# Wide attention: ScalarE copies a tile's heads ahead of the next tile's two value parts, and the second tile's tokens ahead of the first exponentials

### What does this kernel compute?

```python
def _L1_attn_ref(x, Wq, Wkv, Wo, bo, rel_emb):      # h, d = 16, 64
    ...
    q = (x @ Wq).reshape(b, n, h, d).transpose(0, 2, 1, 3)
    kv = x @ Wkv
    k, v = jnp.split(kv, 2, axis=-1)
    ...
    dots = jnp.einsum('bhid,bhjd->bhij', q, k) * scale
    dots = dots + _rel_bias(rel_emb, n)[None]
    attn = jax.nn.softmax(dots, axis=-1)
    out = jnp.einsum('bhij,bhjd->bhid', attn, v)
    out = out.transpose(0, 2, 1, 3).reshape(b, n, h * d)
    return out @ Wo + bo
...
x = x + _L1_attn_ref(_layernorm(x, axis=-1), L1_attn_Wq, L1_attn_Wkv, L1_attn_Wo, L1_attn_bo, L1_attn_rel_emb)
```

### Which lines change?

In ScalarE's program the copy of tile 1's transposed tokens moves ahead of the first exponentials, and in each round the heads of tile c are copied after four of the next tile's six parts, with the two value parts behind them. No instruction is added or left out, and no other engine's program changes.

```diff
+                feats(eng, 1)
                 exps(0)
                 for c in range(TILES):
+                    if 0 < c < TILES - 1:
+                        feats(eng, c + 1)
                     if c + 1 < TILES:
-                        feats(eng, c + 1)
-                        for u in range(PARTS):
+                        for u in range(4):
                             part_to(eng, c + 1, u)
                     heads_out(c)
                     if c + 1 < TILES:
+                        for u in range(4, PARTS):
+                            part_to(eng, c + 1, u)
                         exps(c + 1)
```

### What does the profiler show before the change?

How to read it: one execution, slowest core, us unless ns; L and a number is a source line. 1 busy time by engine, 2 the same in 40 slices (tenths; PEclk the granted TensorE clock), 3 DMA queues, 4 the chain that set the end, 5 groups by cost and what they waited for, 6 DMA issues and landing times.

```text
span 1166.9 us, 31400 instructions
## 1 busy us (share of the span) xinstructions
PE 1020.8 (87%) x12940; PEld 806.1 (69%) x12941; DVE 632.4 (54%) x1292; ACT 468.6 (40%) x1354; POOL 234.2 (20%) x522
## 2 busy tenths in 40 slices
PE   7999999979988789998699999998999958746993
PEld 5777777667766656666477777776878746536993
DVE  3777777745777522232277777773424345553441
ACT  2655555555656301111265555662332224330110
POOL 2211211231121210000142111110000030062553
PEclk9999999987999779999799999999999978667997
DMA  7111111099202210011521111105200044012221
GB/s 207 39 45 38 44 41 38 20 261 382 63 2 75 64 47 30 27 36 59 191 69 41 45 38 47 37 21 196 96 1 2 2 137 154 3 36 73 49 47 23
DMA packets 56467, 82.50 MB, mean 71 GB/s; under 512 B 9476, under 2 KB 38047, under 8 KB 56048
## 3 DMA queue, kind: packets, MB, share of 16 engines
q1 hardware_dynamic: 49760, 69.07, 19.3%
q0 software_dynamic: 6576, 11.54, 4.0%
HBM read 69.06 MB, written 13.44 MB: 71 GB/s over the span
## 4 chain that ended last, share of the span: by engine, by line
PE 70%; DVE 7%; issue 7%; DMA 6%; ACT 4%; POOL 4%; SPq 2%; POOLq 0%; DVEq 0%; ACTq 0%
PE bank L439 10%; PE bank L451 9%; PE bank L475 5%; PE bank L1898 5%; PE bank L1608 5%; PE bank L1626 4%; DMA out<-work,L1m_token 4%; PE bank L465 3%; PE bank L527 3%; PE bank L1903 2%; POOL out L2610 2%; PE bank L1956 2%; PE bank L1035 2%; PE bank L504 1%; PE bank L407 1%
## 5 line engine op out<-in xcount | busy, mean ns | idle before, releaser
L606 ACT ACTIVATE big<-bank,softmax_max 128x257 f32<-128x257 f32 x256 | 120.3, 482 | 110.9 <-DVE softmax_max L689 110.9
L439 PE MATMUL bank<-big,xw 128*128 128x256 f32 x512 | 141.2, 400 | 0.7 <-DMA big<-in_ctxT 0.6
L451 PE MATMUL bank<-xw,big 128*128 128x256 f32 x512 | 125.0, 387 | 0.0
L695 DVE COPY big<-bank 128x512 f32<-128x512 f32 x128 | 88.5, 691 | 50.9 <-PE bank L475 50.9
L439 PEld LDWEIGHTS bank<-big,xw 128*128 128x128 f32 x512 | 90.1, 195 | 32.2 <-issue 22.8
L451 PEld LDWEIGHTS bank<-xw,big 128*128 128x128 f32 x512 | 93.4, 192 | 14.6 <-issue 2.8
L336 POOL TENSOR_TENSOR big<-big,last_masks 128x8 f32<-128x8 f32 x64 | 15.9, 248 | 331.4 <-DVE big L721 331.4
L475 PE MATMUL bank<-consts,big 128*128 128x128 f32 x512 | 80.4, 280 | 1.8 <-DVE big L695 1.2
L721 DVE TENSOR_TENSOR big<-big,softmax_inverse 128x1028 f32<-128x1028 f32 x64 | 78.6, 1229 | 2.2
L689 DVE TENSOR_REDUCE softmax_max<-bank 128x4 f32<-128x1028 f32 x64 | 78.1, 1220 | 2.5 <-PE bank L465 1.7
L475 PEld LDWEIGHTS bank<-consts,big 128*128 128x128 f32 x512 | 58.5, 140 | 28.7 <-DVE big L695 20.7
(11 more groups left out here) (333 smaller groups left out, 1956.2 us busy)
## 6 DMA issues: line engine op xcount, KB each, us to landing
big<-in_ctxT SPq DMA_DIRECT2D x64, 257.0 KB, 2.7
big<-in_L_ffn_w SPq DMA_DIRECT2D x16, 1024.0 KB, 19.3
big<-in_L_ffn_w1T SPq DMA_DIRECT2D x8, 1024.0 KB, 13.3
big<-in_L_ffn_w2T SPq DMA_DIRECT2D x8, 1024.0 KB, 12.1
work<-row_slots SPq DMA_DIRECT2D x16, 162.5 KB, 2.4
row_slots<-zeros POOLq DMA_DIRECT2D x2, 1280.0 KB
big<-in_L_attn_Wkv SPq DMA_DIRECT2D x1, 2048.0 KB, 11.5
scratch_in<-zeros POOLq DMA_DIRECT2D x2, 960.0 KB
```

The costliest lines, as they stand in the source:

```text
L439: t = eng.matmul(bank_k[:, m], wk[:, k, m * P:(m + 1) * P], ctxT[b % 2][:, k, 0:2 * P], start=k == 0, stop=k == DK - 1)
L451: t = eng.matmul(bank_v[:, c], ctxT[b % 2][:, k, c * P:(c + 1) * P], wv[:, k], start=k == 0, stop=k == DK - 1)
L606: t = eng.activation(probs[b % 2][:, r], bank_s[:, r], ACT.Exp, bias=neg_max[:, b % 2, r:r + 1], accum_out=row_sum[:, b % 2, r:r + 1])
L695: eng.tensor_copy(probsT[:, c], bank_pT).then_inc(pT_ready, 1)
```

### How fast was the old version?

| | |
|---|---|
| time, median of 3 runs | 1167.59 us (1162.94 to 1169.0) |
| the profiled execution: its own time | 1168.62 us |
| its span in the trace | 1166.9 us |
| mean granted TensorE clock | 0.928 |
| TensorE busy over the span | 1020.8 us (87%) |
| ScalarE busy over the span | 468.6 us (40%) |
| VectorE busy over the span | 632.4 us (54%) |
| L1898, projections of queries and keys | 512 matmuls, 60.5 us |
| L1956, output projection | 128 matmuls, 29.8 us |

### Did it help?

Change in run time: -0.63%.

| | before | changed |
|---|---|---|
| median of 5 runs each | 1167.01 us | 1159.09 us |
| lowest to highest | 1162.94 to 1169.0 us | 1153.51 to 1164.47 us |
| the profiled execution: its own time | 1168.62 us | 1153.51 us |
| its span in the trace | 1166.9 us | 1151.8 us |

The ratio of the two is 0.9937, 95% interval 0.9908 to 0.9966: the changed kernel is faster, by 4.0 to 10.7 us. Its profiled execution is the fastest of the five, so the 15.1 us between the two spans are more than the change is worth. They can be split at three places that both traces have: the start of the last L504 ahead of the stage, the start of the last scores (L1933) of the eighth tile, and the end.

The account below looks back on a forecast made before the run. The prediction took TensorE to set the pace between about 800 and 940 us, at 18.42 us per tile. Savings of 2.4 + 1.9 + 3.8 = 8.1 us gave 1160 us, range 1156 to 1164.5.

Parts of the forecast that it names:

- The pause at the first tile: At tile 0 TensorE waits 2.91 us for ScalarE's copy of the second tile's tokens; copying first takes about 2.4 us off.
- The clock no longer falls behind that pause: After tile 0's pause the granted clock holds, so the 64 projections, 9.04 us against 7.14 in other tiles, save 1.9 us.
- The output projection's wait for the copies of the heads: In each tile the heads' copies end about 1 us sooner; only the wait goes, six of 0.64 us, 3.8 us.
- A seventh such wait: The last of seven waits for the heads' copies, 1.0 us, lies behind the last scores and is off the path.
- The value copies, now 1 us later: They end near 820.4, before their banks are needed; the exponentials at 821.65 still find ScalarE free, so no new wait.
- The rival, a clock that falls once in each tile: Denser TensorE work drops the clock in six tiles, 1.9 us each (11.4 us), ending near 1171 us; slower by over 0.5%: 0.04.

### Why was the prediction right?

The forecast was 1160 us, with 8.1 us saved in three terms and nothing given back. The change made the kernel 7.9 us faster (1159.09 us median against 1167.01; ratio 0.9937, interval 0.9908 to 0.9966). **The main cause is that TensorE, which sets the pace of this stage, no longer waits for copies that stood too far back in ScalarE's order**: the stage shrank from 130.57 to 121.10 us, 9.47 us, and when the changed kernel was profiled again from 130.57 to 121.09. With the tokens' copy alone moved it was 4.06 us shorter, with the heads' copies alone 5.42 us, and the two add up to the whole. That 8.1 us lie so near the 7.9 of the medians is in part luck: the three terms missed the stage's 9.47 us by 1.4, and the runs do not show why the medians differ by less than the stage.

- *The pause at the first tile, while TensorE waits for the copy of the second tile's tokens, 2.4 us: right.* From the last output matmuls of the layer before (L504) to the first projections behind the pause it took 5.66 us and now takes 3.22: 2.44 us.
- *The clock no longer falls behind that pause, 1.9 us: right in kind, 0.3 us too large.* The 64 pieces of the query and key projections take 7.41 us instead of 9.04, at a granted clock of 1.00 (2.4 GHz) where it had been 0.50 (1.2 GHz) for some 3 us. The 1.9 us came from the 7.14 us that the chain of waits gives the other tiles, which it counts from the modelled end of the work ahead; the timeline has 7.31 us there, and 7.41 behind a wait, so 1.63 us could come back. That the pause is what costs it was shown apart: with three matmuls that no result uses put into the pause, and ScalarE's order left alone, the weighing of the first tile came 1.63 us sooner than without them, once in the kernel before and once in the one with only the heads' copies moved. Both traces with the pause of 2.9 us have the fall behind it, and none of the five in which TensorE waited 0.5 us or less there. The pause is not the only thing that decides: with a filling of 7 us the clock had fallen before the filling began, and what made it fall there was not tried. The Trainium skill says in "TensorE: Matmul & The Clock Gate", section "What's actually happening", that the gate judges TensorE's activity in windows that run free of the program; the traces agree in that the fall lay at different places of programs that are alike up to the pause: in the scores of one execution, 1.8 us after the start of L504, and just behind the pause in two, 5.8 and 6.0 us after it.
- *The output projection's wait for the copies of the heads, six times 0.64 us, 3.8 us: the mechanism was right, the size was not.* This is the term that was mis-sized: each tile gave 0.90 us (from one tile to the next it takes 17.52 us instead of 18.42), 5.4 us in all. I took the idle time that the profile prints, which runs from the modelled end of the transposes. But a matmul that has its operands starts before the one ahead has ended by that model (813.25 against 813.42 in the changed kernel). Without the wait the output projection starts 0.27 us behind the start of the transposes (813.25 against 812.98), with it 1.07 us (820.37 against 819.30); and its sixteen pieces then take 3.62 us instead of 3.72, as their first weights are already loading. 0.80 + 0.10 is the 0.90. The weight-load row of the kernel before had said so beforehand: it stood idle for 0.88 us, not 0.64 (rows below). The Trainium skill says in "TensorE: Matmul & The Clock Gate", section "Step-by-step: what each phase is for", that TensorE pulls weight loads ahead of matmuls in flight; the trace of the changed kernel agrees, with the load at 813.15, inside the transposes.

```profile
820.37 3.32 PEld L1956 LDWEIGHTS bank<-big,work 128*128 128x128 f32 x16 [0.88 <-ACT work L2014]
820.37 3.72 PE L1956 MATMUL bank<-big,work 128*128 128x256 f32 x16 [0.64 <-ACT work L2014]
```

- *A seventh such wait, of 1.0 us, comes after the last scores and lies off the path: right.* It went too, and the last weighing then waited 3.9 us for the softmax instead of 2.9.
- *The value copies, now 1 us later, hold up nobody: right.* The second tile's exponentials start 3.57 us behind the start of the scores in both traces (821.65 against 818.08, 815.33 against 811.76).
- *The rival, a clock that falls once in each tile because TensorE works more densely: did not happen.* The granted clock is 1.00 from 799 to 917 us, and the query and key projections take 7.14 us of the chain in every later tile, as before.

What stays open: the stage saves 9.5 us and the medians differ by 7.9 and 8.0. Both ratio intervals hold 9.5 us (it would be 0.9919), so nothing need be given back, but a loss of a microsecond or two elsewhere is not excluded. Of the two halves the tokens' copy alone, worth 4.06 us in the stage, gave a ratio of 0.9995, and its interval (0.9968 to 1.0022) lies just above the 0.9965 that 4.06 us would be. The first profile after showed 15.1 us, as its parts ahead of and behind the stage were 2.3 and 3.4 us shorter; over eight traces of programs that are alike there, those parts scatter by 5.8 and 6.2 us, and in one place compared the granted clock was 0.50 before and 1.00 after, in another, 11 us earlier, the same eight matmul pieces took 1.99 us before and 3.78 after. The three traces in which the tokens' copy was moved have the three shortest parts behind the stage (233.3 to 234.8 us against 235.0 to 239.5), one of them by only 0.1 us; whether that is chance was not settled. As a gain on top of the stage the 3.4 us of the first profile do not fit the times: 12.9 us in all would be a ratio of 0.989, outside both intervals.

### What carries over to other kernels?

Where an engine with strict order serves a saturated one, look in its order for work that nobody needs soon standing ahead of work that the saturated engine waits for; moving it costs no instruction, and the slack of what is moved back (here 1.4 us ahead of the exponentials) tells whether it is safe. For TensorE, size such a wait from start to start, or from the idle time of its weight loads (0.88 us here, for a gain of 0.90), and not from the idle time of the matmuls (0.64 us), which leaves out the overlap that comes back. Compare the stage, between two instructions that both traces have, and not the spans: here the spans differed by 15.1 us and the stage by 9.5.

### What did the runs show of the hardware?

- A pause of 2.9 us ahead of dense work cost TensorE 1.63 us more than the pause itself in clock, and 2.7 us of matmuls that compute nothing bought just that back, in two traces of two.
- The clock fell once with no pause longer than 1.6 us ahead of it, in the small matmuls of the scores; there a filling of 7 us stood in the place of the pause.
- That filling made the kernel 13.3 us slower by the medians; in its trace the stage is 7.8 us longer and holds, beside the filling, a stall of 3.1 us put down to issue and an output projection at half clock, 5.91 us instead of 3.72. It is more than I expected of added matmuls, and its cause was not isolated.
- One float32 matmul of 128 columns is two pieces in the trace, 0.11 us apart at full clock (64 in 7.14 us), and one of 512 columns two, 0.43 us apart (8 in 3.44 us).
